# A four-layer graph network: places counted beside the first SAGE sum, one-instruction one-hots, and the MLP's second layer a unit at a time

### Which function is being tuned?

```python
h = relu(layernorm(x))
# 1: edge MLP
ef = concat(h[src], h[dst])
m = leaky_relu(layer_norm(ef @ w1 + b1, g1, be1), 0.2)
m = leaky_relu(layer_norm(m @ w2 + b2, g2, be2), 0.2) * edge_weight[:, None]
x = x + segment_sum(m, dst)
# 2: two SAGE convolutions, each
summed, cnt = segment_sum(h[src], dst), segment_sum(1, dst)
out = (summed / maximum(cnt, 1)) @ W_l + b_l + h @ W_r
# 3: attention by source, four heads
scores = leaky(h @ Wk.T)[src] * segment_sum((h @ Wq.T)[dst], src)[dst]
alpha = softmax of the scores over the edges with the same src, mean over heads
x = x + leaky(segment_sum(alpha * (h @ Wl.T + bl)[dst], src))
# 4: GCN, with self loops
out = segment_sum((h @ W)[src] * dinv[src] * w * dinv[dst], dst) + b
```

### What was edited?

Three things change.

1. `Scatter.vector`: the keys relative to the visited tile are no longer made by an instruction of their own; one instruction adds the tile's base and compares with the row of node numbers.
2. The MLP: the reciprocals of both normalizations, and the second layer's addition and leaky step, are made once for the two groups of a unit. The two leaky steps of layer 1 stand behind the second normalization of both groups, and before the second layer's addition.
3. The sort: the places of edges within their column are compared beside the first SAGE sum and kept as 16-bit floats. The rows of sources that this needs are loaded there. The turned low digits of the sort, two instructions of ScalarE before, become one of VectorE.

```diff
 # Scatter.vector
-            dve.wait_ge(self.onehot_ready, v * groups + groups)
-            dve.tensor_scalar(self.local[:], self.keyF[:, bass.ds(first, S)], self.z.tile_base[:, bass.ds(a, 1)], None,
-                              ALU.add).then_inc(self.local_ready, 1)
-            dve.wait_ge(self.local_ready, v + 1)
             for h in range(groups):
                 dve.wait_ge(self.product_done, v * S + (h * G + G))
-                dve.tensor_tensor(self.onehot[:, h * G:h * G + G, :], bcast(self.local[:, h * G:h * G + G], P),
-                                  bcast_mid(self.iota[:], G), ALU.is_equal).then_inc(self.onehot_ready, 1)
+                dve.scalar_tensor_tensor(out=self.onehot[:, h * G:h * G + G, :],
+                                         in0=bcast(self.keyF[:, bass.ds(first + h * G, G)], P),
+                                         scalar=self.z.tile_base[:, bass.ds(a, 1)], in1=bcast_mid(self.iota[:], G),
+                                         op0=ALU.add, op1=ALU.is_equal).then_inc(self.onehot_ready, 1)
 # SourceCounts, called in the first SAGE sum alone
+    def sync(self, sp, u, p):
+        if not peeled(u):
+            sp.wait_ge(self.compared, u - 1)
+            sp.sem_inc(self.waited, 1)
+        sp.dma_start(self.src_rows[:, p, :], self.z.src_row[bass.ds(u * (S * P), S * P)].partition_broadcast(P)
+                     ).then_inc(self.src_in[p], 16)
+
+    def places(self, dve, u, p):
+
+        if not opening(u):
+            dve.wait_ge(self.compared, u)
+            dve.wait_ge(self.within_ready, u)
+        dve.tensor_copy(self.key8[:], self.z.srcF[:, bass.ds(u * S, S)]).then_inc(self.keyed, 1)
+        dve.wait_ge(self.keyed, u + 1)
+        dve.wait_ge(self.src_in[p], parity_count(u, p))
+        for j in range(S):
+            ins = dve.scalar_tensor_tensor(out=self.same[:, j, :], in0=self.src_rows[:, p, j * P:(j + 1) * P],
+                                           scalar=self.key8[:, j:j + 1], in1=self.earlier, op0=ALU.is_equal,
+                                           op1=ALU.mult, accum_out=self.within[:, j:j + 1])
+        ins.then_inc(self.compared, 1)
+        dve.wait_ge(self.compared, u + 1)
+        dve.tensor_copy(self.z.within[:, bass.ds(u * S, S)], self.within[:]).then_inc(self.within_ready, 1)
 # segment_sum, VectorE
                     scatter.vector(dve, g * S, g * 4)
+                    if counts is not None:
+                        counts.places(dve, g, q)
 # edge_mlp, VectorE
                 def normal1(u, p):
+                    dve.wait_ge(std1, u * 2 + 2)
+                    dve.reciprocal(rstd[:, :, 0, :], std[:, :, 0, :]).then_inc(r1, 1)
+                    dve.wait_ge(r1, u + 1)
                     for q in range(2):
                         g = u * 2 + q
-                        dve.wait_ge(std1, g + 1)
-                        dve.reciprocal(rstd[:, q, 0, :], std[:, q, 0, :]).then_inc(r1, 1)
-                        dve.wait_ge(r1, g + 1)
...
+                def normal2(u, p):
+                    dve.wait_ge(std2, u * 2 + 2)
+                    dve.reciprocal(rstd[:, :, 1, :], std[:, :, 1, :]).then_inc(r2, 1)
+                    dve.wait_ge(r2, u + 1)
+                    for q in range(2):
+                        for j in range(G):
+                            ins = dve.scalar_tensor_tensor(out=y2[:, q, j, :], in0=psH[:, q, j, :],
+                                                           scalar=rstd[:, q, 1, j:j + 1], in1=rowsb[:, 0, :],
+                                                           op0=ALU.mult, op1=ALU.mult)
                     ins.then_inc(y2_ready, 1)
+
+                def message(u, p):
+                    dve.wait_ge(y2_ready, u + 1)
+                    dve.tensor_tensor(y3[:].rearrange("p q j f -> p (q j) f"), y2[:].rearrange("p q j f -> p (q j) f"),
+                                      bcast_mid(rowsb[:, 1, :], S), ALU.add).then_inc(y3_ready, 1)
+                    dve.wait_ge(y3_ready, u + 1)
                     if not opening(u):
-                        dve.wait_ge(weighted_ready, g - 1)
-                    dve.scalar_tensor_tensor(out=out[:, q, :, :], in0=y3[:, q, :, :], scalar=SLOPE,
-                                             in1=y3[:, q, :, :], op0=ALU.mult, op1=ALU.max).then_inc(out_ready, 1)
+                        dve.wait_ge(weighted_ready, u * 2)
+                    dve.scalar_tensor_tensor(out=out[:], in0=y3[:], scalar=SLOPE, in1=y3[:], op0=ALU.mult, op1=ALU.max
+                                             ).then_inc(out_ready, 1)
...
                 skewed(dve, NS, (normal1, 1), (lambda u, p: lookup.vector(dve, u, p), 0),
-                       (lambda u, p: layer2(u, p, 0), 2), (lambda u, p: leaky1(u, p, 0), 1),
-                       (lambda u, p: layer2(u, p, 1), 2), (lambda u, p: leaky1(u, p, 1), 1),
+                       (normal2, 2), (lambda u, p: leaky1(u, p, 0), 1), (lambda u, p: leaky1(u, p, 1), 1), (message, 2),
                        (lambda u, p: scatter.vector(dve, u * S, u * 4), 3))
 # sort_by_source, VectorE
                     for j in range(G):
                         e = q * G + j
-                        dve.scalar_tensor_tensor(out=same[:, q, j, :], in0=src_rows[:, p, e * P:(e + 1) * P],
-                                                 scalar=key[:, p, e:e + 1], in1=earlier[:], op0=ALU.is_equal,
-                                                 op1=ALU.mult, accum_out=within[:, q, j:j + 1])
...
+                def low_turned(u, p):
+                    dve.wait_ge(low_in[p], parity_count(u, p))
+                    if not peeled(u):
+                        dve.sem_inc(freed, 1)
+                        dve.wait_ge(based, u * 2 - 2)
+                    dve.tensor_scalar(lowT[:, p, :, :].rearrange("p j e -> p (j e)"), low_rows[:, p, :],
+                                      z.node_col[:, 0:1], 4.0, ALU.is_equal, ALU.mult).then_inc(lowT_ready, 1)
 # sort_by_source, ScalarE
-                    act.activation(distance[:], low_rows[:, p, :], ACT.Abs, bias=less_node[:]).then_inc(distances, 1)
-                    act.wait_ge(distances, u + 1)
-                    if not peeled(u):
-                        act.wait_ge(based, u * 2 - 2)
-                    act.activation(lowT[:, p, :, :].rearrange("p j e -> p (j e)"), distance[:], ACT.Relu, bias=four[:],
-                                   scale=-4.0).then_inc(lowT_ready, 1)
```

More of the change, by code:

```diff
@@ L375, in __init__ @@
         self.acc = m.psum("acc", [P, 2, 512])
-        self.local = m.sb("local_keys", [P, S])
-        self.local_ready = m.sem("local_ready")
         self.onehot_ready = m.sem("onehot_ready")
@@ L522, in __init__ @@
         self.low, self.high = m.sb("low_onehot", [P, 2, S, P], F16), m.sb("high_onehot", [P, 2, S, z.A], F16)
-        self.tiles, self.acc = m.psum("tiles_row", [P, z.A]), m.psum("counts", [P, z.A])
+        self.src_rows, self.key8 = m.sb("source_rows", [P, 2, S * P], I16), m.sb("source_key8", [P, S])
+        self.same, self.within = m.sb("same", [P, S, P]), m.sb("within8", [P, S])
+        self.rows_psum, self.acc = m.psum("digit_rows", [P, z.A + P]), m.psum("counts", [P, z.A])
+        self.tiles, self.earlier = self.rows_psum[:, 0:z.A], self.rows_psum[:, z.A:z.A + P]
+        self.src_in = [m.sem(f"source_rows_in{p}") for p in range(2)]
+        self.keyed, self.compared, self.within_ready, self.waited = (m.sem(s) for s in (
+            "keyed", "compared", "within_ready", "within_waited"))
         self.links, self.digits_ready = m.sem("digit_links"), m.sem("digits_ready")
@@ L529, in start_vector @@
         link = Link(dve, self.links)
-        link(dve.tensor_scalar(self.tiles[:], self.z.tile_base[:], -1.0 / P, None, ALU.mult))
+        link(dve.tensor_scalar(self.tiles, self.z.tile_base[:], -1.0 / P, None, ALU.mult))
+        link(dve.tensor_scalar(self.earlier, self.z.iota[:], self.z.node_col[:, 0:1], None, ALU.is_lt))
         link(dve.tensor_copy(self.key[:], self.z.srcF[:]))
@@ L618, in _ @@
                     sp.dma_start(bias[:], residual_bias.partition_broadcast(P)).then_inc(bias_in, 16)
+                if counts is not None:
+                    pairs(z, sp, lambda u, p: counts.sync(sp, u, p), z.NS)
             @block.gpsimd
@@ L1066, in leaky1 @@
                                              op0=ALU.mult, op1=ALU.max).then_inc(z_ready, 1)
[L1068 to L1076, removed]
-                    ins.then_inc(y2_ready, 1)
[L1078 to L1081, removed]
+                def normal2(u, p):
[7 more added lines that the diff above has]
+                                                           op0=ALU.mult, op1=ALU.mult)
+                    ins.then_inc(y2_ready, 1)
@@ L1109, in root @@
                     if not opening(u):
-                        act.wait_ge(used, g - 1)
+                        act.wait_ge(used, u)
                     act.activation(std[:, q, layer, :], var[:, q, layer, :], ACT.Sqrt, bias=z.eps[:], scale=1.0 / C
@@ L1135, in weigh @@
```

(26 more changed lines are left out.)

21 lines of the change are left out of this document (3 added, 18 removed).

### Where does the old version spend its time?

How to read it: one execution, slowest core, us unless ns; L and a number is a source line. 1 busy time by engine, 2 the same in 40 slices (tenths; PEclk the granted TensorE clock), 3 DMA queues, 4 the chain that set the end, 5 groups by cost and what they waited for, 6 DMA issues and landing times. The chain is left out here.

```text
span 13828.7 us, 264009 instructions
## 1 busy us (share of the span) xinstructions
PE 7824.1 (57%) x53283; PEld 6951.6 (50%) x53485; DVE 6598.9 (48%) x20359; ACT 6172.1 (45%) x21313; POOL 7858.9 (57%) x8162
## 2 busy tenths in 40 slices
PE   5777777775444444444444886666664187444443
PEld 4666666664444444444333775555553187333333
DVE  6777777776222223222223776555554766222222
ACT  4666666665333332000001776777775176222222
POOL 3555555554777776777774102777775000777776
PEclk8888888887666666666666997666665599666666
DMA  2111111111222222222222223444445654222222
GB/s 65 51 50 51 51 51 51 50 51 47 52 52 52 52 52 56 52 52 52 52 52 55 63 62 89 125 125 127 124 126 103 57 157 127 51 52 52 52 52 57
DMA packets 911962, 950.70 MB, mean 69 GB/s; under 512 B 389311, under 2 KB 650396, under 8 KB 911772
## 3 DMA queue, kind: packets, MB, share of 16 engines
q0 software_dynamic: 260160, 534.29, 14.5%
q1 hardware_dynamic: 651740, 415.73, 12.8%
HBM read 813.62 MB, written 135.81 MB: 69 GB/s over the span
## 5 line engine op out<-in xcount | busy, mean ns | idle before, releaser
L626 POOL DMA_INDIRECT sum_sage_rows<-tabH,sum_sage_index_stage x3232 | 3051.5, 944 | 1171.6 <-issue 1002.3
L451 PE MATMUL sum_sage_acc<-sum_sage_rows,sum_sage_onehot 128*128 128x130 f32 (+1 forms) x8000 | 1696.5, 401 | 2165.8 <-DMA sum_sage_rows<-tabH,sum_sage_index_stage 2150.9
L451 PEld LDWEIGHTS sum_sage_acc<-sum_sage_rows,sum_sage_onehot 128*128 128x128 f32 x8000 | 1595.2, 306 | 2244.2 <-issue 2242.3
L1011 POOL DMA_INDIRECT mlp_ga<-tabA,mlp_index_stage x1616 | 1620.3, 1003 | 1491.1 <-ACT mlp_index_stage L1100 1031.5
L626 POOL DMA_INDIRECT sum_gcn_rows<-tabX,sum_gcn_index_stage x1616 | 1532.3, 948 | 1258.7 <-SPq L612 741.3
L1800 POOL DMA_INDIRECT sorted_edges<-sort_record,sort_rank x1616 | 1568.3, 970 | 633.6 <-issue 459.6
L418 DVE TENSOR_TENSOR sum_sage_onehot<-sum_sage_local_keys,sum_sage_iota_row 128x512 f32<-128x512 f32 x1000 | 678.8, 687 | 2228.2 <-PE sum_sage_acc L451 2210.4
L451 PE MATMUL sum_gcn_acc<-sum_gcn_rows_scaled,sum_gcn_onehot 128*128 128x128 f32 x4000 | 856.7, 405 | 1202.5 <-ACT sum_gcn_rows_scaled L648 1202.5
L451 PEld LDWEIGHTS sum_gcn_acc<-sum_gcn_rows_scaled,sum_gcn_onehot 128*128 128x128 f32 x4000 | 805.8, 310 | 1253.4 <-issue 1252.4
L648 ACT ACTIVATE sum_gcn_rows_scaled<-sum_gcn_rows,kept_one_w 128x128 f32<-128x128 f32 x1616 | 494.0, 388 | 1496.8 <-DMA sum_gcn_rows<-tabX,sum_gcn_index_stage 1496.8
L418 DVE TENSOR_TENSOR sum_gcn_onehot<-sum_gcn_local_keys,sum_gcn_iota_row 128x512 f32<-128x512 f32 x500 | 339.7, 688 | 1148.9 <-PE sum_gcn_acc L451 1141.8
(11 more groups left out here) (415 smaller groups left out, 17629.1 us busy)
## 6 DMA issues: line engine op xcount, KB each, us to landing
sum_attention_values<-sorted_edges SPq DMA_DIRECT2D x101, 1024.0 KB
mlp_target_rows<-dst_row SPq DMA_DIRECT2D x202, 256.0 KB
sum_sage_rows<-tabH,sum_sage_index_stage POOLq DMA_INDIRECT x3232
query_sums_target_rows<-dst_row SPq DMA_DIRECT2D x202, 256.0 KB, 3.2
sort_target_rows<-dst_row SPq DMA_DIRECT2D x202, 256.0 KB
sort_source_rows<-src_row SPq DMA_DIRECT2D x202, 256.0 KB
sort_low_rows<-src_low_row SPq DMA_DIRECT2D x202, 256.0 KB
mlp_ga<-tabA,mlp_index_stage POOLq DMA_INDIRECT x1616
```

Source lines behind the costliest of these rows:

```text
L451: pe.matmul(self.acc[:, bank, 0:self.width], self.onehot[:, j, :], row(j), start=j == 0, stop=j == S - 1).then_inc(self.product_done, 1)
L626: pool.indirect_dma_start(data[:, q, j, 0:C], None, source, bass.IndirectOffsetOnAxis(ap=stage[:, q, j:j + 1], axis=0),).then_inc(landed[q ...
L1011: pool.indirect_dma_start(ga[:, p, j, :], None, tabA, bass.IndirectOffsetOnAxis(ap=stage[:, p, j:j + 1], axis=0),).then_inc(landed[p], 16)
```

### How fast was the old version?

| | before |
|---|---|
| median of 3 | 13842.33 us (13838.68 to 13848.35) |
| profiled execution, its time | 13830.68 us |
| profiled execution, its span | 13828.7 us |
| PE busy | 7824.1 us (57%) |
| DVE busy | 6598.9 us (48%) |
| ACT busy | 6172.1 us (45%) |
| POOL busy | 7858.9 us (57%) |
| mean DMA rate | 69 GB/s |

### What did the forecast say?

VectorE was taken to pace the edge MLP, GpSimd's indirect DMAs the SAGE sum and sort. MLP -200, sort -25, attention sum -20, first SAGE sum +35 gave -210 us: 13,630 us, range 13,500 to 13,770.

### Faster or slower?

Faster: a run takes 3.1% less time than it did.

The changed kernel takes 13413.13 us (median of 3, 13405.76 to 13427.01) where the kernel before takes 13842.33 us: a ratio of 0.9687, 95% interval 0.9674 to 0.970.

A forecast was written before the change was run, and what follows sets the result against it.

The forecast's parts named there:

- VectorE sets the MLP's pace: Edge MLP, 202 units: VectorE paces it, hardly ever waiting for ScalarE (17.5 us); the stage was to gain 200 us.
- Each merger saves the fixed 0.17 us of an instruction, 137 us in all: Edge MLP: four instruction pairs per unit become one each, saving about 0.17 us per merger over 202 units, 137 us.
- 92 us for the instruction that made the local keys: Edge MLP: dropping the local-key instruction saves 0.37 us in each of 250 visits, 92 us.
- 20 us gained in the attention's sum, by the same instruction: Attention sum, where VectorE matters: it may gain 20 us, while the other sums stay with GpSimd.
- 30 us back through ScalarE, since both standard deviations must be there: Edge MLP: both standard deviations needed before the first normalization, plus ScalarE's tail, take back 30 us.
- 25 us in the sort, by shorter DMAs on GpSimd: Sort, paced by 970 ns DMAs: less VectorE traffic spares GpSimd perhaps 15 ns on each of 1616, 25 us gained.
- 35 us lost in the first SAGE sum, by slower gathers and late one-hots: First SAGE sum: comparisons fit VectorE's idle time, but slower 944 ns DMAs and late one-hots after two-visit units cost 35 us.
- The way to a slower kernel: First SAGE sum's gathers slowed, +286 us, MLP gain cut to 150 by waiting for ScalarE: 13,935 us; chance of slower 0.07.

### Why was the prediction too small?

The direction was right, and the stage that would carry it. The size was half of what came (210 us for 429 us), and 165 of the 219 us missing lie in the edge MLP: forecast -200 us, measured -365 us between its first gather and the first gather of the SAGE sum. The main cause of the measured outcome is that stage's regrouping on VectorE: four pairs of instructions per unit made one each, and an order with fewer waits between them. With it alone the kernel took 13482 us against 13839 us, and the stage 327 us less. The step that failed is the price of this regrouping, four mergers at 0.17 us or 137 us, with the idle time between instructions taken to stay as it was. The second and third points below say what it left out.

- **VectorE sets the MLP's pace.** Right in the main. It waited 17.5 us for ScalarE before and 27.5 us after, and what was cut from its period, 13.90 to 12.21 us per unit, gives 1.69 x 202 = 341 us of the 365 us. The prediction didn't mention that VectorE also waited 183 us for TensorE there (163 us after).
- **The missing term: the load of the loop bounds.** The prediction summed instructions and took the idle time between them, 328 us before the target one-hots, as fixed. The load behind it starts 0.1 to 0.2 us after the start of the last product that had to be held back, and the one-hots follow about 2.3 us after that start. Before, each of the two products waited for its own reciprocal, so only the last 0.69 us of work covered the load. With one reciprocal for both, the second product follows the first at once and 1.29 us cover it. The idle time fell to 227.5 us. With one more wait that holds the second product back until the first has ended, and no other difference, it returned to 327.9 us and the kernel took 133 us more (13546 us for 13413 us). With nothing but the merged first reciprocal in the kernel before, it fell to 214.1 us and the kernel to 13681 us, 154 us less, where the prediction's price for one merger is 34 us. The Trainium skill, "Advanced Engine Details and Errata", section "Sequencer Loop", says that engine instructions are pushed into a queue, and that control instructions are executed by the sequencer while other engine instructions can be read and queued. The trace agrees, in that the load, a control instruction, starts 0.45 us before the second product. It also shows a limit: the sequencer stops at an instruction whose wait is not yet met. A one-hot of the MLP that was held back by TensorE in 49 of 250 visits had the sequencer's next record 13 to 15 ns behind its start; in the other 201 visits that record began 473 to 475 ns before it.
- **Each merger saves the fixed 0.17 us of an instruction, 137 us in all.** Too little. Per unit the first normalization gained 0.18 us, and the second layer 0.80 us for three mergers, where 0.51 us were priced. Merging also takes out the gaps between dependent instructions: counted from start to start, the two additions took 1.55 us and the joined one 1.25 us, and the eight normalizing products 2.33 us in two runs and 2.08 us in one; the reciprocals gave 0.17 us and the leaky steps 0.08 us. Together 0.98 us instead of 0.68 us, or 0.3 x 202 = 60 us more. What the merging gave in the second layer and what the new order of its steps gave was not tried apart.
- **92 us for the instruction that made the local keys.** Too much. 0.38 us per visit went, but the one-hot that adds and compares takes 760 ns where the comparison took 690 ns, and the pair of one-hots with the addition behind it took 0.20 us longer in the unit laid side by side. Put in alone, the new one-hots shortened the MLP by 26 us, and VectorE's wait for TensorE before them grew from 90.1 to 125.1 us.
- **20 us gained in the attention's sum, by the same instruction.** Wrong: 667.6 us before, 667.2 us after. VectorE's wait for TensorE there rose from 49.7 to 208.5 us.
- **30 us back through ScalarE, since both standard deviations must be there.** Too much: the wait for them rose by 10 us.
- **The stage added up.** An estimate from the rows above: mergers 0.98 x 202 = 198 us, idle time before the target one-hots 100 us and before the scatter's one-hots 10 us, local keys less the longer one-hots 45 us, waits for TensorE 19 us, less 10 us for ScalarE. That is 362 us of the 365 us.
- **25 us in the sort, by shorter DMAs on GpSimd.** The size was half and the reason wrong. The sort gained 58 us with its scatters at 970 and 971 ns. GpSimd's wait for finished records fell from 159 to 88 us. ScalarE's lighter load is not the reason: with the comparisons moved but ScalarE's two instructions kept, the sort was as short (2086 us for 2145 us). ScalarE's wait for the rows of low digits fell from 467 to 36.5 us there, and its wait for TensorE rose from 129 to 357 us. Whether less work on VectorE or fewer rows in the queue gave the gain stays open.
- **35 us lost in the first SAGE sum, by slower gathers and late one-hots.** The comparisons fit into VectorE's idle time as argued. The loss was 12 us, and the gathers kept their 944 ns. One-hots did come late: TensorE waited 124 us for those of the count (under 2 us before) and 68 us for those of the sum, and 155 us less for gathered rows (824 us for 979 us), so most of it only took the place of another wait.
- **The way to a slower kernel**, 13,935 us with the gathers of the SAGE sum 177 ns longer by comparisons and broadcasts, did not occur.

Some 20 us are in nobody's account. The sum of queries, whose code the change doesn't touch, took 840 us before and 820 us after, and between 815 and 839 us in six other kernels with parts of the change. The cause stays open. The same spread is in every difference of whole kernels above, so terms under 25 us are read from their stage and not from the total.

### What carries over to other kernels?

On an engine that runs a loop whose bounds are loaded at run time, look at what stands right before the load: if it is work whose waits are already met, it hides the load, and a wait between the last two instructions that is not yet met exposes it. Here one such wait cost 133 us. Price the idle time labelled "issue" as something that the order of waits can change, and count it from the start of the last held-back instruction. An instruction made redundant is worth its time only where nobody else is nearly as late: in the attention's sum all of it came back, most as a wait for TensorE, and in the MLP, with the new one-hots put in alone, 35 of 92 us did.

### What did the runs show of the hardware?

- VectorE's sequencer ran ahead of an instruction whose wait was met and stopped at one whose wait was not: in the MLP of the kernel before, the move behind the scatter's second one-hot began 473 to 475 ns before it in 201 visits and 13 to 15 ns after it in the 49 in which it was held back.
- The load of three values for a loop took VectorE's sequencer 753 to 758 ns in the three units shown. From the start of the last held-back product to the first target one-hot, past such a load, it is 2.3 to 2.4 us in four kernels (2.37, 2.30, 2.42 and 2.40 us in the units looked at), while the idle time in between varies from 1.0 to 1.7 us.
- Adding a per-partition scalar and comparing in one instruction took 745 to 760 ns for 512 elements; the comparison of two tensors took 684 to 690 ns, and a multiply and maximum in one instruction, with a constant, 684 to 692 ns.
- TensorE's granted clock was higher where VectorE's period was shorter: 0.85 over the MLP before and 0.85 with the one-hots alone, 0.92 with the regrouping alone, 0.93 in the changed kernel. Windows over the MLP, before and after (columns: the window's length, busy us of PE, PEld, DVE, ACT and POOL with their instructions, granted clock, DMA share, GB/s):

```profile
139.00:3340.00 3201.00, 2351.92 (x14269) 2020.67 (x14470) 2324.65 (x5643) 1977.21 (x9601) 1622.76 (x1619) 0.85 0.19 51
```

```profile
139.00:2973.00 2834.00, 2158.43 (x14269) 1847.32 (x14470) 2150.02 (x4585) 1952.06 (x9602) 1843.06 (x1616) 0.93 0.22 57
```

  The mean over the stage went from 0.85 to 0.93, that is more of it at 2.4 GHz and less at 1.2 GHz, and the same matmuls took 193 us less. What of the gain this gave was not separated.
- The MLP's gathers on GpSimd took 1141 ns on average for 1003 ns, single ones up to 3.24 us. TensorE's matmuls waited 26.1 us for them where they had waited 7.4 us. With the regrouping alone the gathers took 1144 ns, with the one-hots alone 989 ns. Why was not tried.
